# Routing, expert lists and the stages between two layers: lists from VectorE, shared expert in the attention tail, two sums, the first unit's front inside layer 0

### Which function is being tuned?

```python
x = x + L0_attn(layernorm(x))      # causal, ALiBi, 16 heads of 16
x = x + L0_ffn(layernorm(x))       # 4 experts, top 2 of 4; each expert is an attention over its own tokens
x = x + L1_attn(layernorm(x))      # causal, RoPE
x = x + L1_ffn(layernorm(x))       # below

# L1_ffn: T = 4096 tokens, E = 64 experts, I = 128, TOP_K = 8, CAPACITY = 128
gu = x @ shared_gate_up_w
shared = _silu(gu[:, :Is]) * gu[:, Is:] @ shared_down_w
shared = shared * jax.nn.sigmoid(x @ shared_gate_w)
probs = jax.nn.softmax(x @ gate_w, axis=-1)
w, idx = jax.lax.top_k(probs, TOP_K)
w = w / jnp.sum(w, axis=-1, keepdims=True)
onehot = jax.nn.one_hot(e_flat, E, dtype=jnp.int32)          # in order of tokens
pos = take(jnp.cumsum(onehot, axis=0) - 1, e_flat)           # place of a token in its expert's list
buf = zeros(E, CAPACITY + 1, H).at[e_flat, min(pos, CAPACITY)].set(x[tok])
gu_e = jnp.einsum('ech,ehf->ecf', buf, expert_gate_up_w)
out_e = jnp.einsum('eci,eih->ech', _silu(gu_e[..., :I]) * gu_e[..., I:], expert_down_w)
y = out_e[e_flat, slot] * w_flat                             # zero where pos >= CAPACITY
return y.sum over TOP_K + shared
```

### What was edited?

- Layer 1's lists: each of 64 partitions (one an expert) holds the numbers of the tokens that chose it (as 4096 minus the number, zero elsewhere), 128 kept and 1024 of the batch. VectorE takes the 8 largest and erases them, 16 times. No position matmul, no scatter, no `list_d`; the 8 small sums and the operations on positions go too. After batch 3 one transpose gives the lists in SBUF.
- The shared expert of batches 0 and 1 runs as tasks of layer 1's attention stage, from the end of batch 3's attention on, between the operations of batch 3's routing; its weights and the first five experts' are loaded there.
- The experts' sums go into two buffers in turn; an addition waits for the one before the last. Both are read and added at the end. Gathers run six experts ahead instead of three.
- Silu on ScalarE replaces Sigmoid and one multiplication on VectorE.
- The masks of the units and the front of the first unit are tasks of layer 0's attention stage; the two stages between go.

```diff
-NR1 = 49
+NR1 = 59
+NW, NX = 5, 8
+NS = 2
...
+class Lead(Layer):
+
+
+    def of(self, i):
+        return Layer("moe", 1, NT, False, 0.5) if i == B else self
...
+def shared_pieces(batches):
+
+    pieces = []
+    for b in batches:
+        pieces += [("tr", b, 0), ("tr", b, 1), ("gt", b)]
+        for c in range(2):
+            pieces += [("gu", b, c, m) for m in range(4)] + [("dn", b, c)]
+    return pieces
...
+        n, before_rx, before_rm, step = (NR1, 19, 27, 0.025) if l1 else (NR0, 13, 13, 0.03)
         for k in range(n):
-            ev.append((t(1.62 + 0.03 * k + (0.1 if k >= before_rm else 0)), ("rc", b, k)))
-        ev.append((t(1.62 + 0.03 * (before_rx - 0.5)), ("rx", b)))
-        ev.append((t(1.62 + 0.03 * (before_rm - 0.5) + 0.05), ("rm", b)))
+            ev.append((t(1.62 + step * k + (0.1 if k >= before_rm else 0)), ("rc", b, k)))
...
-        for k in range(64 if l1 else 16):
-            ev.append((late + 0.043 * k, ("pl", b, k)))
+            ev.append((t(1.62 + step * before_rm + 0.08), ("wt", b)))
+        else:
+            ev += [(late + 0.043 * k, ("pl", b, k)) for k in range(16)]
+    if l1:
+        pieces = shared_pieces(range(NS))
+        at = [17.05, 17.055, 17.90, 18.20, 18.21, 18.22, 18.63, 18.75, 18.9, 19.05, 19.18]
+        at += [19.32 + 0.11 * k for k in range(len(pieces) - len(at))]
+        ev += zip(at, pieces)
+        ev += [(16.0, ("sx", 0)), (17.12, ("wsh", 0)), (17.2, ("sx", 1))]
+        ev += [(17.21 + 0.01 * b, ("s3", b)) for b in range(B - 1)] + [(17.75, ("s3", B - 1))]
+        ev += [(at[pieces.index(("tr", b - 1, 1))] + 0.01, ("sx", b)) for b in range(2, NS + 1)]
+        ev.append((20.25, ("li", 0)))
+        ev += [(at[-1] + 0.1 + 0.01 * x, ("ew", x)) for x in range(NW)]
     if not l1:
+        ev += [(13.0, ("nx", B)), (13.05, ("nv", B)), (13.1, ("fr", B)), (16.1, ("nr", B))]
+        ev += [(15.98 + 0.002 * x, ("xt", B, x // 2, x % 2)) for x in range(4)]
+        for w in range(2):
+            for g2, x, y in ((0, 15.99, 16.05), (1, 17.75, 18.2)):
+                ev += [(x + 0.004 * w + 0.002 * c, ("qp", B, w, g2, c)) for c in range(2)]
+                ev += [(y + 0.05 * w, ("spl", B, w, g2)), (y + 0.05 * w + 0.12, ("qs", B, w, g2))]
+            ev += [(16.3 + 0.05 * w + 0.1 * g, ("ql", B, w, g)) for g in range(2)]
+        ev += [(17.15, ("kz", B)), (17.2, ("bi", 0)), (19.95, ("bn", 0)), (19.96, ("bp", 0)), (20.0, ("br", 0)),
+               (20.05, ("bk", 0)), (20.06, ("bm", 0)), (20.07, ("mk", B, 0))]
...
-        list_d = dram("list_d", (E1 * CAP, 1), I32)
-        ye_d = dram("ye_d", (NTOK + 128, C))
+        ye_d = [dram(f"ye_d{k}", (NTOK + 128, C)) for k in range(2)]
...
                 elif kind == "rm":
-                    w.wait_ge("dve_x", "rc", i, 25)
-                    e.matmul(s[:, 0, :], upper[:, :], routed("mask"), start=True, stop=False)
-                    e.matmul(s[:, 0, :], ones[:, :], routed("pre"), start=False, stop=True).then_inc(S["pe_a"], 1)
+                    w.wait_ge("dve_x", "rc", i, 17)
+                    for t in range(NT):
+                        mm = e.transpose(flat(s)[0:E1, 128 * t:128 * t + 128],
+                                         routed("rep").rearrange("p (t e) -> p t e", e=E1)[:, t, :], ident[:, :])
+                    mm.then_inc(S["pe_a"], 1)
...
+                    e.tensor_copy(rest[:, CAP:], flat(s)[0:E1, :]).then_inc(S["dve_a"], 1)
+                elif kind == "li":
+                    done = O.at("dve_x", *task)
+                    pad, tok = sm[:, 0:2, :].rearrange("p a n -> p (a n)"), sm[:, 2:4, :].rearrange("p a n -> p (a n)")
+                    w.wait_ge("pe_a", *task)
+                    e.tensor_scalar(pad, s[:, 0, 0:E1], 0.0, pid[:, 0:1], ALU.is_equal, ALU.mult).then_inc(S["dve_x"], 1)
+                    e.wait_ge(S["dve_x"], done - 2)
+                    e.scalar_tensor_tensor(tok, s[:, 0, 0:E1], -1.0, pad, ALU.mult, ALU.add).then_inc(S["dve_x"], 1)
+                    e.wait_ge(S["dve_x"], done - 1)
+                    e.tensor_scalar(tok, tok, float(NTOK), None, ALU.add).then_inc(S["dve_x"], 1)
+                    e.wait_ge(S["dve_x"], done)
+                    e.tensor_copy(lists[:, :], tok).then_inc(S["dve_a"], 1)
...
+        rest = XR[0:E1, :, :].rearrange("p t c -> p (t c)")[:, 0:CAP + T]
...
+            w.wait_ge("dve_x", "rc", i, 16)
+            yield e.tensor_tensor(R["rep"], R["mask"], bc(tokid[:, :]), ALU.mult).then_inc(x, 1)
             yield e.tensor_tensor(R["ex"], R["L"], bc(top[:, :, 0:1].rearrange("p t o -> p (t o)")),
                                   ALU.subtract).then_inc(x, 1)
-            yield e.tensor_copy(R["pre"][:, 0, :], carry[:, :]).then_inc(x, 1)
-            for t in range(1, NT):
-                w.wait_ge("dve_x", "rc", i, 17 + t)
-                yield e.tensor_tensor(R["pre"][:, t, :], R["pre"][:, t - 1, :], R["mask"][:, t - 1, :],
-                                      ALU.add).then_inc(x, 1)
-            w.wait_ge("dve_x", "rc", i, 25)
-            yield e.tensor_tensor(carry[:, :], R["pre"][:, NT - 1, :], R["mask"][:, NT - 1, :],
-                                  ALU.add).then_inc(x, 1)
+            w.wait_ge("dve_x", "rc", i, 17)
+            yield e.tensor_scalar(tokid[:, :], tokid[:, :], -float(T), None, ALU.add).then_inc(x, 1)
...
+            w.wait_ge("dve_x", "rc", i - 1, NR1 - 1)
+            yield e.tensor_copy(rest[:, 0:CAP], best[:, :]).then_inc(x, 1)
             w.wait_ge("dve_a", "rm", i)
-            yield e.scalar_tensor_tensor(R["mask"], R["pos"], float(CAP), R["mask"], ALU.is_lt,
-                                         ALU.mult).then_inc(x, 1)
-            w.wait_ge("dve_x", "rc", i, 34)
-            yield e.scalar_tensor_tensor(R["pos"], R["pos"], -float(E1), eoff1[:, :].rearrange("p (o e) -> p o e", o=1).to_broadcast([128, NT, E1]), ALU.mult,
-                                         ALU.add).then_inc(x, 1)
-            w.wait_ge("dve_x", "rc", i, 35)
-            yield e.tensor_tensor(R["pos"], R["pos"], R["mask"], ALU.mult).then_inc(x, 1)
-            w.wait_ge("dve_x", "rc", i, 36)
-            for t in range(NT):
-                yield e.max(v8[:, t, :], R["pos"][:, t, :]).then_inc(x, 1)
-            w.wait_ge("dve_x", "rc", i, 44)
-            yield e.tensor_scalar(sml[:, 192:256], sml[:, 64:128], -1.0, 16384.0, ALU.mult, ALU.add).then_inc(x, 1)
-            w.wait_ge("sc", "pl", i - 1, 63)
-            w.wait_ge("dve_x", "rc", i, 45)
-            yield e.tensor_copy(dlist[:, :], sml[:, 192:256]).then_inc(x, 1)
-            yield e.tensor_copy(tlist[:, :], tokid[:, :]).then_inc(x, 1)
-            w.wait_ge("dve_x", "rc", i, 47)
-            yield e.tensor_scalar(tokid[:, :], tokid[:, :], float(T), None, ALU.add).then_inc(x, 1)
+            for k in range(CAP // 8):
+                w.wait_ge("dve_x", "rc", i, 27 + 2 * k)
+                yield e.max(best[:, 8 * k:8 * k + 8], rest).then_inc(x, 1)
+                if k < CAP // 8 - 1:
+                    w.wait_ge("dve_x", "rc", i, 28 + 2 * k)
+                    yield e.match_replace(rest, best[:, 8 * k:8 * k + 8], rest, 0.0).then_inc(x, 1)
...
-                elif kind == "pl" and l1:
-                    k = task[2]
-                    w.wait_ge("dve_x", "rc", i, NR1 - 1)
-                    e.indirect_dma_start(
-                        out=list_d, out_offset=bass.IndirectOffsetOnAxis(ap=dlist[:, k:k + 1], axis=0),
-                        in_=tlist[:, k // 8:k // 8 + 1], in_offset=None, bounds_check=E1 * CAP - 1,
-                        oob_is_err=False).then_inc(S["sc"], 16)
...
+                elif kind == "wsh":
+                    w.wait_ge("pe_s", "s2", B - 1, 3, ly.nch - 1, ly.nt - 1, 3)
...
+                elif kind == "s3":
+                    w.wait_ge("x1_out", "st", i)
+                    w.wait_ge("pe_s", "s2", B - 1, 3, ly.nch - 1, ly.nt - 1, 3)
+                    e.dma_start(SH[i], tokens(x3_d, i)).then_inc(S[f"sh_res{i}"], 16)
+                elif kind == "ew":
+                    w.wait_ge("pe_v", "pv", B - 1, 3, ly.nch - 1, ly.nt - 1)
+                    expert_weights(e, i, S["first_weights"])
...
+                elif kind == "kz":
+                    w.wait_ge("pe_s", "s2", i - 1, 3, 1, NT - 1, 3)
+                    e.dma_start(KS[96:99, :, :, :].rearrange("p g h n -> p (g h n)"), d["c_zero"]).then_inc(
+                        S["unit_zero"], 16)
+                elif kind == "bi":
+                    w.wait_ge("pe_v", "pv", B - 1, 3, 1, NT - 1)
+                    e.dma_start(unit_iota, d["c_iota"].to_broadcast([B * E0 + 1, T])).then_inc(S["unit_iota"], 16)
+                elif kind == "bn":
+                    w.wait_ge("dve_x", "rc", B - 1, 40)
+                    e.dma_start(nf_d.rearrange("u o -> o u"), nfl[0:1, :]).then_inc(S["unit_counts"], 16)
+                elif kind == "bp":
+                    w.wait_ge("unit_counts", "bn", 0)
```

(103 more changed lines are left out.)

402 lines of the change are left out of this document (225 added, 177 removed), and 3 rows, old and new, of the table ONE_BANK.

### What did one profiled run look like?

The page is one execution under the profiler, slowest core; times in us unless marked ns, Lnnn a source line. Parts: engine busy times, 40 slices in busy tenths (PEclk is TensorE's granted clock), DMA queues, the critical chain, the costliest instruction groups (busy, mean ns, idle before and its releaser), DMA issues.

```text
span 4898.5 us, 57939 instructions
## 1 busy us (share of the span) xinstructions
PE 3613.8 (74%) x20492; PEld 1629.6 (33%) x20493; DVE 2297.6 (47%) x5504; ACT 2093.5 (43%) x4537; POOL 1180.6 (24%) x942
## 2 busy tenths in 40 slices
PE   4898988385787957978579786793788788708775
PEld 2343434132322323323233233221234334305553
DVE  3666664161373514734246342552766767412222
ACT  1665554153364623646237462371455455401111
POOL 1132231300210002000020001102333556470453
PEclk7999999687898879989789897896899899858887
DMA  5454351502422025120341203303333322102556
GB/s 145 136 156 139 100 158 36 137 24 63 126 53 54 21 67 132 43 54 21 91 111 40 54 28 93 95 21 106 93 89 111 89 68 75 29 22 75 127 134 156
DMA packets 326647, 413.32 MB, mean 84 GB/s; under 512 B 52220, under 2 KB 283076, under 8 KB 316726
## 3 DMA queue, kind: packets, MB, share of 16 engines
q1 hardware_dynamic: 298308, 369.41, 26.8%
q0 software_dynamic: 26624, 35.82, 3.5%
q10 hardware_dynamic: 1024, 0.59, 0.0%
HBM read 236.22 MB, written 160.01 MB: 81 GB/s over the span
## 4 chain that ended last, share of the span: by engine, by line
PE 47%; DVE 20%; DMA 8%; issue 7%; ACT 6%; POOL 5%; SPq 3%; PEldq 2%; ACTq 1%; PEld 0%; POOLq 0%; DVEq 0%; another core or an unknown queue 0%
PE PSUM L622 12%; PE PSUM L600 8%; PE PSUM L585 8%; DVE M L789 8%; PE PSUM L533 6%; DVE M L792 5%; ACT P L756 3%; POOL list_d L1133 2%; DVE PSUM L795 2%; PE PSUM L644 2%; PE PSUM L567 2%; DMA ye_d<-P,lists 2%; DMA qk_d<-PH 2%; PE PSUM L1490 2%; DMA P<-xw_d,lists 1%
## 5 line engine op out<-in xcount | busy, mean ns | idle before, releaser
L756 ACT ACTIVATE P<-PSUM 128x512 f32<-128x512 f32 (+2 forms) x3520 | 1557.7, 504 | 819.3 <-PE PSUM L600 513.2
L789 DVE TENSOR_REDUCE M<-PSUM 128x1 f32<-128x896 f32 (+3 forms) x960 | 938.2, 1023 | 691.2 <-PE PSUM L585 687.4
L585 PE MATMUL PSUM<-KS,QS 99*128 99x512 bf16 (+3 forms) x3520 | 931.2, 355 | 445.3 <-SPq L1685 254.0
L600 PE MATMUL PSUM<-QS,KS 101*128 101x512 bf16 (+2 forms) x3520 | 1062.7, 345 | 142.0 <-ACT P L756 93.9
L622 PE MATMUL PSUM<-P,VA 128*17 128x512 f32 (+3 forms) x7040 | 793.7, 522 | 8.8 <-ACT P L756 8.8
L516 POOL TENSOR_TENSOR QF<-QF,PH 128x1024 f32<-128x1024 f32 (+1 forms) x98 | 174.8, 1783 | 2279.0 <-ACT PH L720 2249.9
L792 DVE TENSOR_REDUCE M<-PSUM 128x1 f32<-128x640 f32 (+6 forms) x704 | 585.0, 831 | 189.1 <-PE PSUM L585 185.6
L600 PEld LDWEIGHTS PSUM<-QS,KS 101*128 101x128 bf16 x3520 | 327.0, 99 | 989.2 <-ACT P L756 612.7
L585 PEld LDWEIGHTS PSUM<-KS,QS 99*128 99x128 bf16 x3520 | 296.7, 102 | 904.8 <-SPq L1685 261.2
L795 DVE CUSTOM_DVE_ANT_0 PSUM<-PSUM,mask 128x128 f32<-128x128 f32 x1024 | 284.8, 301 | 266.4 <-PE PSUM L585 266.4
L533 PE MATMUL PSUM<-XT,W 128*128 128x512 f32 x656 | 349.5, 662 | 25.1 <-issue 11.2
(11 more groups left out here) (182 smaller groups left out, 3383.8 us busy)
## 6 DMA issues: line engine op xcount, KB each, us to landing
qk_d<-PH SPq DMA_DIRECT2D x192, 256.0 KB
xg_d<-GX SPq DMA_DIRECT2D x19, 1152.0 KB, 10.8
yg_d<-GX SPq DMA_DIRECT2D x17, 1152.0 KB, 8.6
QS<-qk_d SPq DMA_DIRECT2D x48, 384.0 KB, 4.5
KS<-qk_d SPq DMA_DIRECT2D x48, 384.0 KB, 6.0
XF<-xg_d SPq DMA_DIRECT2D x18, 1024.0 KB, 6.5
VA<-n_L_ffn_expert_gate_up_w SPq DMA_DIRECT2D x64, 256.0 KB, 2.8
qk_d<-PH SPq DMA_DIRECT2D x108, 128.0 KB
```

The lines of the kernel that those rows point to most:

```text
L585: mm = e.matmul(slot_heads(s, hb)[:, x, a:b], QS[0:KA, g, h + x, 128 * qt:128 * qt + 128], KS[0:KA, g, h + x, a:b], start=True, stop=True)
L600: mm = e.matmul(s[:, 0:q1 - q0], KS[0:KB, g, j, 128 * kt:128 * kt + 128], QS[0:KB, g, j, q0:q1], start=True, stop=not diag, skip_group_che ...
L756: e.activation(P[:, m % NP, 0:q1 - q0], s[:, 0:q1 - q0], ACT.Exp, scale=ly.scale).then_inc(S["act_p"], 1)
L789: e.tensor_reduce(m[:, 0, qt, h:h + hb], v[:, :, 0:kn], AX.X, ALU.max).then_inc(S["dve_a"], 1)
```

### How fast was the old version?

| what | us |
|---|---|
| time, median of 3 runs (lowest to highest) | 4899.85 (4897.77 to 4906.6) |
| the profiled execution: its own time, its span | 4900.31, 4898.5 |
| PE busy over the span | 3613.8 (74%) |
| DVE (VectorE) busy | 2297.6 (47%) |
| ACT (ScalarE) busy | 2093.5 (43%) |
| POOL (GpSimd) busy | 1180.6 (24%) |
| L1133 POOL, scatter into `list_d`, x256: busy, mean | 253.6, 0.991 |
| PE busy in the window 4300 to 4400 | 0.0 |
| L1490, L1499, L1482 PE in the window 4412 to 4898 (shared expert): busy | 119.4, 60.2, 21.7 |
| L1517, L1524, L1507 PE there (experts): busy | 83.6, 45.3, 32.1 |
| granted clock, mean of the span | 0.87 |

### Did it help?

Faster: a run takes 4.4% less time than it did.

The changed kernel takes 4692.53 us (median of 8 runs, 4677.28 to 4705.07) against 4906.19 us (median of 8 runs of the kernel before, 4897.77 to 4919.04). The ratio is 0.9563, with a 95% interval of 0.9545 to 0.9582: about 214 us less. The profiled execution took 4687.15 us with a span of 4685.4 us, so the two spans differ by 213.1 us.

A forecast was written before the change was run, and what follows sets the result against it. The prediction took the kernel as a row of stages with barriers, each priced by itself: 4900 - 60 - 135 - 34 + 10 + 75 = 4756, stated as 4750 us, 8 times in 10 between 4690 and 4815.

The forecast's parts named there:

- the last routing: Batch 3's routing to the first expert: searches replace scatters, shared pieces run between them; experts start near 4402, 135 us off.
- the loss in layer 1's first batches: Layer 1, batches 0 to 2: searches on busy in-order VectorE put 25 us per batch on the path, 75 us lost.
- the end: After the experts: reading the second sum costs 10 us.
- The gain between layer 0 and the units: Layer 0's tail: first unit's front moves under attention, masks beside the scatters; 60 us off.
- the experts' stage: The 64 experts: two sums and earlier gathers let PE close up, 300 us instead of 334.
- The rival: VectorE's searches take three times the copy's rate, about 4 us each, giving 5090 us; any slower result had chance 0.04.

### Why was the prediction right, and where it was wrong?

The kernel was forecast to drop from about 4900 to 4750 us and dropped by 214 us, to 4692.5 us. The direction held, and three of the five terms came within 14 us: the last routing, the loss in layer 1's first batches, and the end. The gain between layer 0 and the units was put too high, and the experts' stage was mis-sized by 70 us. The time lies only 2.5 us above the lower edge of the stated range, 4690 to 4815 us.

**What made the kernel faster.** Two stretches of the last part gave 233 us, the start gave 52 us, and attention of layer 1 gave 62 us back. From batch 3's last projection to the first expert it took 278.1 us before and 149.0 us after; the 64 experts took 340.3 us before and 235.9 us after. The experts' gain comes from two additions in flight together with gathers six ahead. Undoing the first alone put the stage at 339.9 us, undoing the second alone at 302.0 us, undoing both at 350.7 us.

**The last routing, the lists and the shared expert: forecast 135 us off, measured 129.** The argument was that scatters and a shared expert done by itself stood behind the last routing, and that 31 operations of 1.3 us on VectorE (41 us) would replace the scatters while PE did the shared expert between them. The operations took 1.33 to 1.35 us each. With the shared expert put behind the finished list this stretch took 199.8 us, so its overlap with the searches is worth 51 us; about 65 us are the exchange of scatters for searches, and 13 us lie between the end of those and the first expert, where a stage boundary with its loads went; they were not taken apart. The size was reached with some luck. The forecast's own parts (17 us of routing, 41 of searches, 30 behind the list) end at 4375 us, yet it put the first expert at 4402 and gave no reason for the 27 us between. Measured from the routing's first operation, these parts took 28, 51 and 39 us, 118 in all against the 115 that it allowed. The first expert's start before was taken from a wait that belonged to a later gather, the one issued after the first addition; it fell near the right time only because PE's first pass over an expert's rows began at 4532.6 us.

**The experts: forecast 34 us off, measured 104. This is the step that failed.** The forecast saw that PE was busy 72 of 100 us there and that it waited for additions, and then wrote 300 us for the new stage with no division behind it. PE's own busy time, 235 of the 340 us, was the number to begin from. The stage fell to 235.9 us, but that the two agree is partly chance, since PE's busy time itself fell to 209 us as its granted clock rose from 0.85 to 0.92. GpSimd was nearly as full: a gather takes 1.3 us of its queue and an addition 1.9 us, the 0.3 us between two issues counted, so 64 of each need about 204 us. In the changed kernel one addition followed another in a median of 3.2 us, which is just that. What holds the last 27 us of the stage was not taken apart.

What the forecast did not see is that two chains held PE through one GpSimd queue. An addition that waits for the one before it blocks the gather behind it in that queue, and a late gather stops PE, which delays the next addition. With the wait for the previous addition back, VectorE waited 203 us for buffers that additions still read, and an expert took 5.2 us instead of 3.3. With the gathers back at three ahead, PE waited for gathered rows again (67 us of PE's own waits, against 7). The theory made after seeing the two traces, that serial additions alone had set the pace and three ahead was far enough, was wrong as well: that run was expected within 15 us of the changed kernel and was 66 us longer in this stage. PE turns the rows of an expert two experts before it finishes one, so a lead of three experts is in effect a lead of one. Beginning from both undone, early gathers alone give 11 us, a second addition alone 49 us, and the two together 115 us.

From issue to landing an addition took a median of 3.8 us before. After, the 32 into one buffer took 3.9 us and the 32 into the other 5.3 us, where a few updates of the semaphore are missing from the trace; over all 64 it is 4.6 us. The Trainium skill (DMA: Bandwidth & Descriptors, section on the anatomy of one DMA, SWDGE path) gives a fit of about 2.0 us plus the bytes over 436,000 per us; for 128 rows of 1 KB that is an estimate of 2.3 us, and these indirect additions took 1.5 us longer before and 2.3 us longer after, so here the measurement decides.

**Batches 0 to 2 in layer 1: forecast 75 us lost, measured 62.** The forecast said that VectorE, busy two thirds of the time and running in order, could not take 41 us of searches packed into 37 us without delaying attention by some 25 us a batch. With the searches of these three batches cut to 64 columns, which leaves most of their tokens out of the lists, attention took 912.9 us instead of 977.2, close to the 915.6 us of the kernel before. About 105 us of VectorE's work was removed and 64 us of time came back, so over a third of the searches did run in idle time. In the changed kernel VectorE stood at 160 of 200 us and PE fell from 160 to 152. The Trainium skill says that the queues of VectorE, ScalarE and GpSimd are strict FIFO (PSUM — Partial Sum Buffer, section Engine vs sequencer instructions); the trace agrees, each 1.35 us search stands whole before the next score maximum, as the one at 3752.79 us does before the maximum at 3754.07 us.

**Between layer 0 and the units: forecast 60 us off, measured 30 at unit 0 and 52 at the start of layer 1 in the profiled execution.** The two stages went, but in the static order the first unit's splitting on GpSimd came ahead of the 16 scatters of batch 2 and waited for its projection until 804 us. Batch 2's scatters ended 23 us later than before, and the load into the tile that they read, batch 3's routing and its last scatter came later with them, the last one by 32 us. The forecast priced the tasks that moved and not the queue they were put into. With the splitting behind the scatters the last scatter came 15 us earlier and unit 0 8 to 15 us earlier, but the whole kernel took 4690.6 us, no measurable change. The units by themselves differ between executions. From unit 0's first maxima to the start of layer 1 it took 2367 us in the profiled execution of the changed kernel, 2382 to 2392 us in the six profiled executions of its variants, and 2389 us before; the program of the units is the same in all the variants. These six began layer 1 8 to 16 us later than that execution did, and 35 to 44 us earlier than the kernel before, so some 8 to 16 of the 52 us may be the spread between executions and not the change. What makes the units vary was not settled.

**The end: forecast 10 us lost, measured 10.3.** The second sum is read from ScalarE's queue after the last addition, and the chain ends with a 15 us load of it.

**The rival** was that a search takes three times as long as a copy of the same width, which would have made 5090 us. The searches took as long as a copy: 1.35 us for 1152 columns, beside 1.22 us for a copy of 1024.

### What carries over to other kernels?

For a pipelined stage, work out each engine's own busy time first, the gaps between its issues counted. The stage can fall to about the longest of them (here it fell to 236 us, with PE busy 235 us before and GpSimd's queue needing about 204), and PE's can shrink with it, here to 209 us. A guess between the old time and that floor has to name the wait that stays. Count a prefetch from where the consumer takes the data up, not from where it finishes. Where a blocking wait and prefetches share one in-order queue, treat them as one loop: deepening the prefetch or relaxing the wait alone gave 11 and 49 us here, and both together 115. When tasks move into an earlier stage, look at what each engine's queue held there, since one task that waits holds all behind it.

### What was not expected of the hardware?

- An operation that takes the 8 largest of a row took 0.22 us over 64 columns and 1.35 us over 1152, and one that erases eight found values 0.20 us and 1.33 us: fp32 from SBUF on 64 partitions, at the rate of a plain copy. Taking the first 128 of 1152 entries for 64 experts in this way keeps VectorE busy for about 43 us a batch, against 82 us for 64 scatters at 1.28 us each from GpSimd.
- Two indirect additions in flight, to different buffers, cost each little: the median from issue to landing went from 3.8 to 4.6 us while the pace rose from one in 5.3 us to one in 3.4 us and the DMA engines' busy share from 0.56 to 0.77. The longer landings are nearly all in one of the two buffers (5.3 against 3.9 us); why was not settled.
- PE's granted clock over the experts went from 0.85 to 0.92 with the gaps gone, and its busy time for the same work from 235 to 209 us; with one addition at a time it was 0.84 again, and 234 us.
